# Layer norm statistics of two rows by one interleaved instruction, in a graph network's dense stages

**Profiler page.** The page is one execution under the profiler, slowest core; times in us unless marked ns, Lnnn a source line. Parts: engine busy times, 40 slices in busy tenths (PEclk is TensorE's granted clock), DMA queues, the critical chain, the costliest instruction groups (busy, mean ns, idle before and its releaser), DMA issues.

```text
span 4053.7 us, 54925 instructions
## 1 busy us (share of the span) xinstructions
PE 2035.2 (50%) x12363; PEld 1700.7 (42%) x12363; DVE 1888.2 (47%) x8740; ACT 1251.3 (31%) x2912; POOL 2722.4 (67%) x2779
## 2 busy tenths in 40 slices
PE   3444444489955444444899991000000000699995
PEld 2333333378843333333788880000000000688885
DVE  3333333355534333333688883111111111599999
ACT  0110111068840101110677771111111111355554
POOL 4677777767646777777675006777767777577776
PEclk8665666689976666665899995555555555655555
DMA  7443443167731111111666661111111111455554
GB/s 282 156 141 125 140 139 109 42 197 246 247 112 41 47 47 46 46 46 42 188 208 212 207 192 59 46 46 46 46 44 47 46 46 46 155 183 187 183 184 137
DMA packets 288449, 482.71 MB, mean 119 GB/s; under 512 B 65296, under 2 KB 119640, under 8 KB 288392
## 3 DMA queue, kind: packets, MB, share of 16 engines
q1 hardware_dynamic: 212712, 364.18, 27.0%
q0 software_dynamic: 75680, 117.90, 10.7%
HBM read 286.54 MB, written 208.65 MB: 122 GB/s over the span
## 4 chain that ended last, share of the span: by engine, by line
POOL 39%; PE 25%; issue 19%; DVE 11%; DMA 3%; SPq 2%; ACT 0%; DVEq 0%; POOLq 0%; ACTq 0%
POOL got L500 23%; POOL hop L508 9%; POOL msg_sum L508 7%; PE ps L838 6%; PE ps L871 4%; PE ps L873 4%; PE ps L902 3%; DVE res L1055 2%; DVE stats L986 2%; PE ps L876 2%; PE ps L552 1%; DVE yy L1095 1%; SPq L1354 1%; DMA got<-in_x_dram,st_gat 1%; DVE junk L349 1%
## 5 line engine op out<-in xcount | busy, mean ns | idle before, releaser
L576 PE MATMUL ps<-part,src_eq 128*128 128x129 f32 x16 | 4.2, 442 | 1004.0 <-DMA part<-hop 1004.0
L500 POOL DMA_INDIRECT got<-n_table,st_gat x392 | 373.7, 953 | 183.0 <-issue 118.2
L508 POOL DMA_INDIRECT msg_sum<-run,st_sca x392 | 387.3, 988 | 147.9 <-issue 118.3
L500 POOL DMA_INDIRECT got<-in_x_dram,st_gat x392 | 379.1, 967 | 154.5 <-issue 116.1
L508 POOL DMA_INDIRECT hop<-run,st_sca x392 | 383.8, 979 | 119.4 <-issue 119.1
L543 PE MATMUL ps<-ident,got 128*128 128x128 f32 x784 | 176.6, 416 | 557.2 <-DMA got<-n_table,st_gat 283.5
L919 ACT ACTIVATE aT<-ps 128x512 f32<-128x512 f32 x588 | 329.7, 594 | 341.1 <-PE ps L838 333.0
L576 PEld LDWEIGHTS ps<-part,src_eq 128*128 128x128 f32 x16 | 3.6, 329 | 1004.4 <-DMA part<-hop 1004.4
L349 DVE CUSTOM_DVE_ANT_0 junk<-ps,hot 128x256 f32<-128x256 f32 x392 | 166.5, 425 | 531.9 <-PE ps L373 531.9
L543 PEld LDWEIGHTS ps<-ident,got 128*128 128x128 f32 x784 | 155.8, 222 | 567.5 <-issue 297.2
L500 POOL DMA_INDIRECT got<-x_table,st_gat x196 | 189.5, 967 | 298.7 <-SPq L1370 239.3
(11 more groups left out here) (226 smaller groups left out, 5622.4 us busy)
## 6 DMA issues: line engine op xcount, KB each, us to landing
hop<-zeros SPq DMA_DIRECT2D x66, 774.0 KB
rin<-msg_sum SPq DMA_DIRECT2D x196, 258.0 KB
xin<-in_x_dram SPq DMA_DIRECT2D x196, 256.0 KB, 3.8
msg_sum<-zeros SPq DMA_DIRECT2D x33, 774.0 KB
hin<-hop SPq DMA_DIRECT2D x98, 258.0 KB
rin<-hop SPq DMA_DIRECT2D x98, 258.0 KB
n_table<-res SPq DMA_DIRECT2D x98, 256.0 KB
hin<-n_table SPq DMA_DIRECT2D x98, 256.0 KB
```

The source lines that it names most:

```text
L500: pool.indirect_dma_start(got[:, h, g, j, 0:c], None, tab, bass.IndirectOffsetOnAxis(ap=st_gat[:, h, g, j:j + 1], axis=0)).then_inc(ph.gat ...
L508: pool.indirect_dma_start(ph.table, bass.IndirectOffsetOnAxis(ap=st_sca[:, h, j:j + 1], axis=0), run[:, h, j, :], None, bounds_check=bound ...
```

**Timings so far.**

| What | Value |
|---|---|
| Time, median of three runs | 4057.29 us |
| The profiled execution's own time | 4055.71 us |
| Its span | 4053.7 us |
| VectorE busy, whole span | 1888.2 us (47%) |
| TensorE busy, whole span | 2035.2 us (50%) |
| d1, 900 to 950 us: busy PE / DVE / ACT | 50.00 / 28.96 / 43.64 us, granted clock 1.00 |
| d3, 3600 to 4000 us: busy PE / DVE / POOL | 369.34 / 398.60 / 291.99 us, granted clock 0.52 |
| `bn_stats` of one row, in d3 and of `vout` in d2 | 279 and 277 ns |
| `bn_aggr` of one row, in d3 | 149 ns |
| Four `bn_stats` in a row, one piece of the timeline | 0.86 us |

**Task.**

```python
def _layer_norm(h, gamma, beta):
    mu = jnp.mean(h, axis=-1, keepdims=True)
    var = jnp.mean(jnp.square(h - mu), axis=-1, keepdims=True)
    return (h - mu) * jax.lax.rsqrt(var + EPS) * gamma + beta
...
h = x @ W_enc.T + b_enc
for l in range(2):
    m = jnp.concatenate([h[row], h[col]], axis=-1)
    m = jax.nn.relu(m @ Wm1[l].T + bm1[l])
    m = m @ Wm2[l].T + bm2[l]
    agg = jax.ops.segment_sum(m, col, num_segments=N_NODES)
    upd = jnp.concatenate([h, agg], axis=-1) @ Wu[l].T + bu[l]
    h = _layer_norm(h + upd, gamma[l], beta[l])
return h @ W_out.T + b_out
...
# the second network: two hops of weighted sums over edges, gated; its two halves are 64 features each
x = _layernorm(x + _L0_gnn_ref(...), axis=-1)
x = _layernorm(x + _L1_gnn_ref(...), axis=-1)
```

**Change tried.**

`bn_stats` writes count, mean and sum of squared deviations of its input's even elements, then the same of its odd ones. Before, its input is one row, and `bn_aggr` merges the two halves. After, its input is two rows read alternately (element 0 of row 0, element 0 of row 1, element 1 of row 0, ...), so that its two triples are the two rows' own. Each instruction then reads 256 elements with a stride of a row; there are two for a unit in place of four. The `bn_aggr` instructions, their buffer and their semaphores are gone. The square root scales the sum of squares by 1/128.

```diff
-        stats = sb("stats", [P, 2, RING, QUAD, 6])
-        mv = sb("mv", [P, 2, RING, QUAD, 2])
+        stats = sb("stats", [P, 2, RING, QUAD // 2, 2, 3])
...
+        def each_row(tile, c):
+            return tile.rearrange("p a h c -> p (a h) c")[:, :, c]
...
             def deviation(t):
-                act.wait_ge(ph.var, t.u + 1)
-                act.activation(sd[:, 0, t.slot, :], mv[:, 0, t.slot, :, 1], ACT.Sqrt,
-                               bias=eps[:, 0:1]).then_inc(ph.std, 1)
+                act.wait_ge(ph.stats, t.u + 1)
+                act.activation(sd[:, 0, t.slot, :], each_row(stats[:, 0, t.slot], 2), ACT.Sqrt,
+                               bias=eps[:, 0:1], scale=1.0 / D).then_inc(ph.std, 1)
... (deviation2 and deviations2 alike, with stats2)
             def statistics(k, t, value, s_stats):
-                for j in range(QUAD):
-                    last = dve.bn_stats(stats[:, k, t.slot, j, :], value[:, j, :])
+
+                for a in range(QUAD // 2):
+                    last = dve.bn_stats(stats[:, k, t.slot, a].rearrange("p h c -> p (h c)"),
+                                        value[:, 2 * a:2 * a + 2, :].rearrange("p h e -> p e h"))
                 last.then_inc(s_stats, 1)
-
-            def moments(k, t, s_stats, s_var):
-
-                dve.wait_ge(s_stats, t.u + 1)
-                own_wait(dve)
-                for j in range(QUAD):
-                    last = dve.bn_aggr(mv[:, k, t.slot, j, :], stats[:, k, t.slot, j, :])
-                last.then_inc(s_var, 1)
...
             def first_shift(t):
                 dve.wait_ge(ph.recip, t.u + 1)
-                dve.scalar_tensor_tensor(out=shift[:, t.slot, :], in0=mv[:, 0, t.slot, :, 0], scalar=-1.0,
+                dve.scalar_tensor_tensor(out=shift[:, t.slot, :], in0=each_row(stats[:, 0, t.slot], 1), scalar=-1.0,
                                          in1=rstd[:, 0, t.slot, :], op0=ALU.mult, op1=ALU.mult)\
                    .then_inc(ph.shifted, 1)
...
-                    last = dve.tensor_scalar(res[:, t.slot, j, :], vout[:, t.slot, j, :], mv[:, 1, t.slot, j, 0:1],
+                    last = dve.tensor_scalar(res[:, t.slot, j, :], vout[:, t.slot, j, :], stats[:, 1, t.slot, j // 2, j % 2, 1:2],
...
             if ph.turn == 1:
                 in_step(dve, [(0, counts_high), (4, first_scale), (0, counts_parts), (3, first_statistics),
-                              (4, first_shift), (3, first_moments)])
+                              (4, first_shift)])
             elif ph.turn == 2:
                 in_step(dve, [(4, first_scale), (0, counts_high), (7, residual), (4, first_shift), (0, counts_parts),
-                              (8, last_scale), (3, first_statistics), (7, last_statistics), (3, first_moments),
-                              (8, last_norm), (7, last_moments)])
+                              (8, last_scale), (3, first_statistics), (7, last_statistics),
+                              (8, last_norm)])
             else:
-                in_step(dve, [(7, last_statistics), (0, degree_floor), (5, gate_negative), (7, last_moments),
+                in_step(dve, [(7, last_statistics), (0, degree_floor), (5, gate_negative),
                               (0, degree_inverse), (2, hops), (9, last_scale), (2, gate_arguments), (0, degrees),
                               (9, last_norm)])
```

More of the change, by code:

```diff
@@ L748, in __init__ @@
                     self.stats = sem(f"{name}_stats")
-                    self.var = sem(f"{name}_var")
                     self.std = sem(f"{name}_std")
@@ L754, in __init__ @@
                     self.stats2 = sem(f"{name}_stats2")
-                    self.var2 = sem(f"{name}_var2")
                     self.std2 = sem(f"{name}_std2")
@@ L962, in deviation2 @@
             def deviation2(t):
-                act.wait_ge(ph.var2, t.u + 1)
-                act.activation(sd[:, 1, t.slot, :], mv[:, 1, t.slot, :, 1], ACT.Sqrt,
-                               bias=eps[:, 0:1]).then_inc(ph.std2, 1)
+                act.wait_ge(ph.stats2, t.u + 1)
+                act.activation(sd[:, 1, t.slot, :], each_row(stats[:, 1, t.slot], 2), ACT.Sqrt,
+                               bias=eps[:, 0:1], scale=1.0 / D).then_inc(ph.std2, 1)
             def deviations2(t):
@@ L969, in deviations2 @@
                     return
-                act.wait_ge(ph.var2, t.u + 1)
+                act.wait_ge(ph.stats2, t.u + 1)
                 for slot in (t.slot - 1, t.slot):
-                    act.activation(sd[:, 1, slot, :], mv[:, 1, slot, :, 1], ACT.Sqrt,
-                                   bias=eps[:, 0:1]).then_inc(ph.std2, 1)
+                    act.activation(sd[:, 1, slot, :], each_row(stats[:, 1, slot], 2), ACT.Sqrt,
+                                   bias=eps[:, 0:1], scale=1.0 / D).then_inc(ph.std2, 1)
             if ph.turn == 1:
@@ L1014, in first_statistics @@
                 statistics(0, t, quad(product_bank(ph, t)), ph.stats)
-            def first_moments(t):
-                moments(0, t, ph.stats, ph.var)
             def first_scale(t):
@@ L1041, in last_statistics @@
                 statistics(1, t, vout[:, t.slot], ph.stats2)
-            def last_moments(t):
-                moments(1, t, ph.stats2, ph.var2)
             def last_scale(t):
```

**Outcome.** Change in run time: -0.54%.

The changed kernel takes 4036.45 us, median of five runs (4028.59 to 4038.57), beside 4056.86 us before in the same comparison: ratio 0.9946, 95% interval 0.9934 to 0.9958, so 20.4 us less. The point forecast was 4053 us; the time of the other side, 4030 us, was nearer. The execution of which the profile was kept was the fastest of the five, 4028.59 us; the other four took 4035.91 to 4038.57. So the two profiles differ by 27.1 us (4055.71 and 4028.59), and what they show outside of d3's steps need not hold for the median.

What follows compares the result with a forecast made beforehand. The prediction took TensorE to bound d1 and d2, and a chain of VectorE and GpSimd turns d3. Drains of 3 us plus d3 steps of 0 to 3 us gave 3 to 6 us, so 4053 us, range 4028 to 4058.

Steps and rivals of the forecast that it cites:

- the time of the other side: Whole kernel: about 4030 us if d3's last norm starts at add_x's end; faster by over 0.2% had chance 0.33.
- Their drains: Ends of d1 and d2: only the drains get shorter, about 1 us a stage; with d3's drain 3 us.
- d3 is a chain of turns between VectorE and GpSimd: d3's steps: join, L1067, bias, L1112, add_x, L1055 take turns; VectorE's 398.60 of 400 us is partly standing still.
- Shorter statistics win nothing in d3: d3, beside the join: shorter statistics only make L1067 wait longer.
- Beside add_x the two engines are balanced: d3, beside add_x: L1105 comes up earlier but should wait; 0 to 0.03 us x 98, 0 to 3 us.
- The strongest other way: d3, beside add_x: L1105 isn't held, only L1055 is; 0.26 x 98 = 25 us, about 4030 us.
- the better chance, 0.63: Whole kernel: a time within 0.2% of before, chance 0.63; slower had 0.04.

**Why the prediction was right in its range and wrong in its point.**

The main cause of the measured outcome: in the last dense stage, d3, the four `bn_aggr` of a unit stood on VectorE's path from the end of gate_negative to the last norm, beside GpSimd's addition add_x, and that path was the longer of the two by about a quarter of a microsecond. Without them a step takes 5.48 us in place of 5.73, and from the first to the last of the 98 joins the stage takes 523.6 us in place of 543.5. With the aggregations kept and only moved to stand beside the join (GpSimd's addition into `vout`), where VectorE's next instruction was held anyway, the kernel took 4036.66 us beside 4055.41, with the same step of 5.48 us.

- In d1 and d2, the two earlier dense stages, nothing is gained but their drains, since TensorE sets their pace: right as far as the runs can tell. With the change in these two alone the kernel took 4054.07 us beside 4055.41 (ratio 0.9998, interval 0.9988 to 1.0008), although VectorE was busy for 105.33 us in place of 125.22 of 150 in the middle of d2. Their drains, put at about 1 us each, are too small for these runs. The same 1 us for d3's drain came out: from its last join to the end of the kernel 10.0 us in place of 10.9.
- d3 is a chain of turns between VectorE and GpSimd, and its VectorE is busy partly with standing: right. The 4-element instruction on `hin` beside the join (L1067) took 0.78 us before and 0.25 us when 0.38 us of aggregation was put in front of it, and it ended with the join both times. The Trainium skill's page SBUF — State Buffer, section "Who interferes with whom", has the rule that an instruction of VectorE with two SBUF inputs contends with one of GpSimd that reads SBUF, and that one with at most one SBUF input outside the 2-port modes does not. The trace agrees on both: the 8-element addition of two SBUF tiles grew from 0.17 to 0.31 us and ended with add_x, and the 4-element reciprocal of the square root, one input, kept its 0.16 us beside add_x. L1067 has one SBUF input and was held all the same, so by this rule it ran in a 2-port mode, which the trace doesn't show.
- Shorter statistics win nothing in d3, because the next instruction is held until the join ends: right. They fell from 0.86 to 0.75 us and the instruction on `hin` grew from 0.78 to 0.88; with the one-row statistics left as they were and only the aggregation moved, the step came out the same 5.48 us.
- Beside add_x the two engines are balanced, the small 8-element addition ahead of the last norm (L1105) will be held without the aggregation, and so nothing is won (0 to 3 us over the steps): this step failed. That the addition would be held was right. Wrong was what I let follow from it. I set its start (4.15 us after the join's) beside add_x's end (4.18) and called the sides even, but the side of VectorE ends where the last norm starts, at 4.44, and GpSimd, done with add_x, waits for that norm before its next join. Before, VectorE was late by 0.26 us. I had in effect assumed that the addition and the instruction behind it would still take their 0.29 us from add_x's end on. Held, the addition ended 0.02 us after add_x (4.19 and 4.17), and the last norm started at 4.19. The term was 20 us (543.5 less 523.6), not 0 to 3.
- The strongest other way was put at 0.26 us a step, 25 us, for the reason that the small addition isn't held and only the last norm is. Its size a step was about right (0.25 us in the median step; 20 us over the stage, as the first and last steps gained little or nothing and about every fourth of the others 0.17 us), its reason was not, since the addition is held. Of what I had worked out only this way led below 4050 us, so that the range, down to 4028 us, held the measured 4036.45 us was in part luck; the better chance, 0.63, stood on a time within 0.2% of before, and it was 0.54% less.
- What remains beside the 20 us of the steps and the 1 us of the end is not the change's own for certain. The same changed kernel, timed twice, was 20.4 and 25.9 us faster, with 523.6 and 523.3 us from first to last join. In the eight profiles the time ahead of d3's first matmul varied from 3473.2 to 3478.2 us, and from there to the first join from 18.2 us, where the granted clock rose from 0.50 to 1.00 after 6.2 us, to 22.8 us, where it rose after 15.8; what sets that moment I did not settle.

**What to carry to other kernels.**

Where two engines take turns, an instruction that is held counts as busy, so a busy share of 100% doesn't say that its work sets the time: find the instructions that end together with the other engine's, and ask for each stretch between them which side arrives last, measured at the instruction that starts the other's next turn. Work may then be moved into a stretch where its engine stands anyway; here a reordering of two stages, with nothing removed, gave as much a step as the removal. After the gain the limit in that stretch is the other engine, and more of the same gives nothing: moving a further reciprocal of 0.19 us out of it brought the small addition up 0.06 us sooner and left the step at 5.48 us.

**What the runs showed of the hardware that was not expected.**

- A held instruction was nearly done when its turn came. The 8-element addition takes 0.17 us alone, but held beside add_x it ended 0.02 us after add_x's end, and the last norm, two places behind it, started there too. The time that it stands hides the start of what follows: before, 0.29 us passed from the start of that addition to the last norm; after, 0.02 us from add_x's end.
- `bn_stats` over 256 elements read with a stride of one row took 415 ns in d3 beside 279 ns for 128 elements in a row, and two of them took 0.75 us where four took 0.86. No run reads 256 elements without the stride, so its own cost isn't shown; pairing the rows saves only 0.11 us of four rows' statistics; the aggregation that it makes needless took 0.37 us.
- TensorE's granted clock rose from 0.50 to 1.00 at between 3483 and 3494 us in the eight profiles, 6.2 to 15.8 us after d3's first matmul, with the engine busy ahead of the rise in each; a unit's 16 matmuls on the gates took 3.52 us at the low level (1.2 GHz) and 1.90 us at the full one (2.4 GHz).
